# One sequence after the other in a state-space scan, with fp32 spreads over 32 rows

## What was changed

All 16 items of sequence 0 come first, then those of sequence 1; an item is two groups of the same 32 channels' quarter `q`. dt, u, b and c are computed for sequence 0 ahead of the loop and for sequence 1 in items 3 to 8 of it. dt and u are spread in fp32 straight from the 32 rows of the quarter, no parts, no moves; the spread of u for an item alternates with that of dt for the next one, which sits on the next 32 rows. The batches of the reduction are four items of two groups. x is loaded in two halves. The reduction, scale and reciprocal of the FFN weights move from ahead of the loop into item 4. One read instead of five is VectorE's. The two products that keep TensorE busy in each item from 22 on go; those after the loop use a zeroed operand.

```diff
-ITEMS = [[(g, 0), (g, 1)] for g in range(WHOLE)]
-ITEMS += [[(g, s), (g + 1, s)] for s in range(NSEQ) for g in range(WHOLE, NG, 2)]
+ITEMS = [(gl, q, s) for s in range(NSEQ) for gl in range(0, NGL, 2) for q in range(QD)]
-VEC_READS = (3, 5, 7, 24, NI - 1)
+VEC_READS = (NI - 1,)
...
-            sp.dma_start(first[:, :], first_in).then_inc(s_first, 16)
-            sp.dma_start(mat[:, W_B:W_ID + 1, :], mats[:, W_B:W_ID + 1, :]).then_inc(s_bc, 16)
+            sp.dma_start(first[:, 0:F_X + SEQ], first_in[:, 0:F_X + SEQ]).then_inc(s_first, 16)
+            sp.dma_start(mat[:, W_B:W_ID, :], mats[:, W_B:W_ID, :]).then_inc(s_bc, 16)
+            sp.dma_start(first[:, F_X + SEQ:], first_in[:, F_X + SEQ:]).then_inc(s_x1, 16)
+            sp.dma_start(ident, mats[:, W_ID, :]).then_inc(s_id, 16)
+            sp.dma_start(red[:, :], red_in).then_inc(s_red, 16)
             sp.dma_start(wq[:, :], wq_in).then_inc(s_wq, 16)
...
 # VectorE, ahead of the loop
-            dve.wait_ge(s_wq, 16)
-            nc.vector.tensor_reduce(wam[:, :], blocks(wq[:, :]), AX.X, ALU.max,
-                                    apply_absolute_value=True).then_inc(w_steps, 1)
...
+            positive(0)
+            first_b_c()
+            first_dt_u()
...
 # VectorE, in the loop
+                if i == 4:
+                    weight_scales()
+                if i == 5:
+                    positive(1)
...
 # TensorE
+            def spread_to(o, src, i, k):
+                gl, q, s = ITEMS[i]
+                rows = slice(32 * q, 32 * q + 32)
+                return mm(o[:, k * SEQ:(k + 1) * SEQ], sel[rows, gl + k, :, :].rearrange("p d n -> p (d n)"),
+                          src[rows, seq_cols(s)])
...
             def spread_item(i):
...
-                if i >= N0 + 2:
-                    keep_warm(2, U_BANK[i % NU_BANK])
-                spread_to(bank[U_BANK[i % NU_BANK]], i, uu, part[:, 1, :, :], du3[:, 1, :, :]).then_inc(u_sp, 1)
+                for k in range(2):
+                    spread_u(i, k)
+                    if i + 1 < NI:
+                        spread_dt(i + 1, k)
...
             def keep_warm(n, b):
                 for _ in range(n):
-                    mm(bank[b][:, :], sel[:, 0, :, :].rearrange("p d n -> p (d n)"), du3[:, 0, 0, :])
+                    mm(bank[b][:, :], idle[:, 0:P], idle[:, :])
```

More of the change, by code:

```diff
@@ L41 @@
 NV = V_LOGA + NG
+F_DT, F_ID4 = NV, NV + P
+F_X = F_ID4 + 32
 (W_B, W_C, W_ID, W_FR, W_FI, W_COS, W_SIN, W_NSIN, W_K, W_V, W_R, W_O, W_CEN, W_G) = range(14)
@@ L46 @@
 (C_LAM0, C_FIRST, C_LAM, C_EPS, C_D1, C_1MK, C_1MV, C_1MR) = range(8)
-NF = 4
-NM = 8
+NGL = NG // QD
 NB, NH = 4, 8
-WHOLE = 8
-ITEMS = [[(g, 0), (g, 1)] for g in range(WHOLE)]
-ITEMS += [[(g, s), (g + 1, s)] for s in range(NSEQ) for g in range(WHOLE, NG, 2)]
+ITEMS = [(gl, q, s) for s in range(NSEQ) for gl in range(0, NGL, 2) for q in range(QD)]
 NI = len(ITEMS)
-N0 = NI - (NG - WHOLE) // 2
-BATCHES = [list(range(i, i + 4)) for i in range(0, WHOLE, 4)] + [[i, i + 1] for i in range(WHOLE, NI, 2)]
+N0 = NI // NSEQ
+BATCHES = [list(range(i, i + QD)) for i in range(0, NI, QD)]
 BATCH_OF = [b for b, items in enumerate(BATCHES) for _ in items]
@@ L70 @@
 NU_BANK = len(U_BANK)
-BC_BANK = (4, 7)
+Z_BANK, B_BC, C_BC = 1, 7, 4
 PREP_BANK = 7
@@ L82, with build @@
 G_BANK, UP_BANK = (7, 4, 0, 2), (5, 6, 1, 3)
-def build(nc, first_in, mats, wq_in, pick_in, out):
+def build(nc, first_in, mats, wq_in, red_in, out):
     with ExitStack() as ctx:
@@ L94, in sems @@
             return [sem(f"{name}{i}") for i in range(n)]
-        first = sb("first", [P, T + NV + P])
-        xt, vec, w_dt = first[:, 0:T], first[:, T:T + NV], first[:, T + NV:]
+        first = sb("first", [P, F_X + T])
+        vec, w_dt, id4, xt = first[:, 0:NV], first[:, F_DT:F_DT + P], first[:, F_ID4:F_X], first[:, F_X:]
         mat = sb("mat", [P, NW + 1, P])
@@ L101, in build @@
         wq = sb("wq", [P, WQN])
-        pick = sb("pick", [P, 92])
-        id3, red = pick[0:96, 0:32], pick[:, 32:92]
-        idle = sb("idle", [P, SEQ], BF16)
+        red = sb("red", [P, 60])
+        idle = sb("idle", [P, T], BF16)
         cst = sb("cst", [P, 8])
@@ L110, in build @@
         diag = sb("diag", [P, P])
[L111 to L113 removed]
+        sel = sb("sel", [P, NGL, DL, NST])
         biasb = sb("biasb", [P, P])
@@ L250, in tiles_of, with seq_cols @@
             return range(t0, t0 + n)
+        def seq_cols(s):
+            return slice(s * SEQ, (s + 1) * SEQ)
         def slots(a, i):
[L254 to L257, removed]
+            return a[:, seq_cols(ITEMS[i][2])].unsqueeze(1).to_broadcast([P, 2, SEQ])
         block = ctx.enter_context(nc.Block())
@@ L292, in _, with second_dt_u @@
                 nc.gpsimd.memset(seqs(a[:, :])[:, :, 0:1], 0.0).then_inc(g_prep, 1)
[L295 to L306, removed]
-            pool.wait_ge(c_ok, 1)
+            pool.wait_ge(s_first, 16)
+            nc.gpsimd.tensor_copy(sel[:, 2:, :, :], id4[:, 2 * DL:].rearrange("p (g d) -> p g d", d=DL).unsqueeze(3)
+                                  .to_broadcast([P, NGL - 2, DL, NST])).then_inc(sel_g, 1)
+            pool.wait_ge(c_ok, 1)
+            def second_dt_u():
+                c = seq_cols(1)
+                pool.wait_ge(sp_pos, 2)
+                pool.wait_ge(sp_abs, 6)
+                nc.gpsimd.tensor_tensor(dtt[:, c], pos[:, c], neg[:, c], ALU.add).then_inc(dt_ok, 1)
+                pool.wait_ge(dt_ok, 2)
+                pool.wait_ge(s_x1, 16)
+                nc.gpsimd.tensor_tensor(uu[:, c], dtt[:, c], xt[:, c], ALU.mult).then_inc(u_ok, 1)
             def read(i):
+                if i == N0:
+                    pool.wait_ge(c_ok, 2)
                 pool.wait_ge(state_ok, i + 1)
@@ L372, in _ @@
                 if i == 6:
+                    second_dt_u()
+                if i == 8:
                     pool.wait_ge(w_steps, 3)
@@ L414, in _, with softplus @@
             act.wait_ge(s_first, 16)
-            step(nc.scalar.activation(cst[:, C_LAM0:C_LAM0 + 1], vec[:, V_DECAY:V_DECAY + 1], ACT.Exp), 'decay')
-            step(nc.scalar.activation(cst[:, C_FIRST:C_FIRST + 1], vec[:, V_FIRST:V_FIRST + 1], ACT.Exp), 'first')
             step(nc.scalar.activation(asc[:, :], vec[:, V_LOGA:V_LOGA + NG], ACT.Exp), 'minus A')
-            step(nc.scalar.activation(cst[:, C_D1:C_D1 + 1], vec[:, V_D:V_D + 1], ACT.Identity, bias=1.0), 'd plus 1')
-            step(nc.scalar.activation(cst[:, C_1MK:C_1MR + 1], vec[:, V_MK:V_MR + 1], ACT.Identity, scale=-1.0, bias=1.0), '1 - mix')
+            def softplus(s):
+                c = seq_cols(s)
+                z = bank[PREP_BANK if s else Z_BANK][:, 0:SEQ]
+                act.wait_ge(z_mm, s + 1)
+                nc.scalar.activation(neg[:, c], z, ACT.Abs, bias=vec[:, V_DTB:V_DTB + 1]).then_inc(sp_abs, 1)
+                act.wait_ge(sp_abs, 3 * s + 1)
+                nc.scalar.activation(neg[:, c], neg[:, c], ACT.Exp, scale=-1.0).then_inc(sp_abs, 1)
+                act.wait_ge(sp_abs, 3 * s + 2)
+                nc.scalar.activation(neg[:, c], neg[:, c], ACT.Ln, bias=1.0).then_inc(sp_abs, 1)
@@ L420, in _ @@
+            softplus(0)
             act.wait_ge(a_prep, prepared['minus A'])
             step(nc.scalar.activation(asc[:, :], asc[:, :], ACT.Copy, scale=-1.0), 'A')
[L424 to L436, removed]
@@ L437, in _ @@
-            act.wait_ge(a_prep, prepared['d plus 1'])
-            step(nc.scalar.activation(diag[:, :], ident, ACT.Copy, scale=cst[:, C_D1:C_D1 + 1]), 'diag')
+            act.wait_ge(a_prep, prepared['A'])
             def decay(i):
@@ L444, in decay @@
                     act.wait_ge(state_ok, i - NB + 1)
-                (g0, s0), (g1, s1) = ITEMS[i]
+                gl, q, _ = ITEMS[i]
                 a, dt = seqs(av[i % NB][:, :]), seqs(bank[DT_BANK[i % 2]][:, :])
[L447 to L451, removed]
@@ L452, in decay @@
-                ins.then_inc(decay_ok, 1)
[L454 to L462, removed]
@@ new lines, in second_b_c @@
+            def second_b_c():
+                c = seq_cols(1)
+                act.wait_ge(c_mm, 2)
+                nc.scalar.activation(brep[:, c], bank[PREP_BANK][:, 0:SEQ], ACT.Identity,
+                                     bias=vec[:, V_BB:V_BB + 1]).then_inc(b_ok, 1)
+                nc.scalar.activation(crep[:, c], bank[PREP_BANK][:, SEQ:T], ACT.Identity,
+                                     bias=vec[:, V_CB:V_CB + 1]).then_inc(c_ok, 1)
+            def prep(g):
+                if g == 1:
+                    step(nc.scalar.activation(cst[:, C_D1:C_D1 + 1], vec[:, V_D:V_D + 1], ACT.Identity, bias=1.0), 'd plus 1')
+                    act.wait_ge(s_id, 16)
+                    act.wait_ge(a_prep, prepared['d plus 1'])
+                    step(nc.scalar.activation(diag[:, :], ident, ACT.Copy, scale=cst[:, C_D1:C_D1 + 1]), 'diag')
+                if g == 2:
+                    step(nc.scalar.activation(cst[:, C_LAM0:C_LAM0 + 1], vec[:, V_DECAY:V_DECAY + 1], ACT.Exp), 'decay')
```

(202 more changed lines are left out.)

75 lines of the change are left out of this document (10 added, 65 removed).

## The computation

```python
def _L0_attn_ref(x, log_A, B_w, B_b, C_w, C_b, D_skip, dt_w, dt_b):
    dt = jax.nn.softplus(jnp.einsum('bsd,ed->bse', x, dt_w) + dt_b)
    A = -jnp.exp(log_A)
    b = jnp.einsum('bsd,nd->bsn', x, B_w) + B_b
    c = jnp.einsum('bsd,nd->bsn', x, C_w) + C_b
    def step(h, inp):
        x_t, dt_t, b_t, c_t = inp
        A_bar = jnp.exp(A[None] * dt_t[..., None])
        h = A_bar * h + (dt_t * x_t)[..., None] * b_t[:, None, :]
        return (h, jnp.einsum('bdn,bn->bd', h, c_t) + D_skip * x_t)
    ...
x = _layernorm(x + _L0_attn_ref(...))   # then a Fourier layer, a time mix (RWKV), an FP4 FFN
```

## The kernel as it stood

| what | us |
|---|---|
| time, median of 3 runs | 128.14 (127.38 to 128.81) |
| the profiled execution, its own time | 127.27 |
| its span, slowest core | 125.5 |
| VectorE / TensorE / GpSimd / ScalarE busy | 99.8 / 96.5 / 74.7 / 60.9 |
| first scan starts, last scan ends | 15.00, 77.1 |
| granted TensorE clock, 36 to 58 us and 58 to 81 us | 0.66 and 0.89 of full |

### Profiler output for the unedited kernel

How to read it: one execution, slowest core, us unless ns; L and a number is a source line. 1 busy time by engine, 2 the same in 40 slices (tenths; PEclk the granted TensorE clock), 3 DMA queues, 4 the chain that set the end, 5 groups by cost and what they waited for, 6 DMA issues and landing times.

```text
span 125.5 us, 1630 instructions; the slowest of 8 cores (123.0 to 125.5 us)
## 1 busy us (share of the span) xinstructions
PE 96.5 (77%) x504; PEld 53.1 (42%) x504; DVE 99.8 (80%) x163; ACT 60.9 (49%) x176; POOL 74.7 (60%) x95
## 2 busy tenths in 40 slices
PE   6834999959658858999997686973993797897780
PEld 4302345315433413334452253641982455364570
DVE  0139459999999999996689999985999888999500
ACT  4480573742944686425356632735086713332251
POOL 2026659455868677774826975499825704676722
PEclk9998599999977985555599999998599559999768
DMA  4970032400000000000000000000000000000011
GB/s 116 210 245 10 3 81 71 96 0 5 0 3 0 3 0 0 0 8 0 0 0 0 0 0 0 5 0 0 0 0 3 3 0 0 0 5 0 0 42 42
DMA packets 2265, 2.98 MB, mean 24 GB/s; under 512 B 464, under 2 KB 1872, under 8 KB 2256
## 3 DMA queue, kind: packets, MB, share of 16 engines
q1 hardware_dynamic: 2256, 2.87, 8.7%
HBM read 1.82 MB, written 0.26 MB: 17 GB/s over the span
## 4 chain that ended last, share of the span: by engine, by line
DVE 42%; PE 30%; issue 12%; DMA 5%; POOL 4%; ACT 3%; SPq 1%; POOLq 0%; DVEq 0%
PE bank L937 29%; DVE hh L713 11%; DVE bank L705 9%; DMA wq<-in_wq 5%; DVE hp L854 3%; DVE hn L856 2%; DVE pp L722 2%; POOL rstd L326 2%; POOL ve L324 2%; DVE ham L836 1%; DVE xn L813 1%; DVE xsc L809 1%; DVE hv L832 1%; DVE rec L788 1%; ACT av L451 1%
## 5 line engine op out<-in xcount | busy, mean ns | idle before, releaser
L316 POOL TENSOR_TENSOR pp<-hh,crep 128x512 f32<-128x512 f32 x27 | 35.7, 1325 | 16.2 <-DVE hh L713 15.4
L937 PE MATMUL bank<-du,sel 96*128 96x256 bf16 (+1 forms) x147 | 32.7, 357 | 9.1 <-DVE hh L713 8.9
L713 DVE TENSOR_TENSOR_SCAN hh<-av,bank 128x512 f32<-128x512 f32 x32 | 38.6, 1209 | 0.0
L705 DVE TENSOR_TENSOR bank<-bank,brep 128x512 f32<-128x512 f32 x32 | 21.9, 683 | 5.8 <-PE bank L937 5.8
L937 PEld LDWEIGHTS bank<-du,sel 96*128 96x128 bf16 x147 | 14.0, 109 | 27.4 <-DVE hh L713 13.1
L450 ACT ACTIVATE av<-bank,asc 128x255 f32<-128x255 f32 x24 | 11.5, 477 | 17.7 <-PE bank L937 17.4
L937 PE MATMUL bank<-pp,pick 128*32 128x256 f32 x128 | 12.2, 481 | 1.0 <-DVE pp L722 1.0
L451 ACT ACTIVATE av<-bank,asc 128x255 f32<-128x255 f32 x24 | 11.4, 474 | 0.0
L448 ACT ACTIVATE av<-bank,asc 128x510 f32<-128x510 f32 x8 | 5.5, 684 | 8.7 <-PE bank L937 8.7
L937 PE MATMUL bank<-x2T,wmix 128*128 128x128 f32 (+1 forms) x36 | 7.6, 370 | 2.1 <-ACT x2T L540 2.1
L937 PE MATMUL bank<-dtt,sel 128*128 128x512 f32 x8 | 5.1, 721 | 3.8 <-DVE dtt L688 3.8
(11 more groups left out here) (157 smaller groups left out, 180.1 us busy)
## 6 DMA issues: line engine op xcount, KB each, us to landing
du<-part SPq DMA_DIRECT2D x12, 64.0 KB, 2.0
mat<-in_mats SPq DMA_DIRECT2D x1, 640.0 KB, 8.1
wq<-in_wq SPq DMA_DIRECT2D x1, 560.0 KB, 6.7
first<-in_first SPq DMA_DIRECT2D x1, 341.0 KB, 3.1
out_rows<-yo SPq DMA_DIRECT2D x4, 64.0 KB, 1.6
mat<-in_mats SPq DMA_DIRECT2D x1, 192.0 KB, 3.2
pick<-in_pick SPq DMA_DIRECT2D x1, 46.0 KB, 6.4
```

Source lines behind the costliest of these rows:

```text
L316: nc.gpsimd.tensor_tensor(seqs(pp[i % NH][:, :]), seqs(hh[i % NH][:, :]), slots(crep, i), ALU.mult).then_inc(read_g, 1)
L705: nc.vector.tensor_tensor(driven, driven, slots(brep, i), ALU.mult).then_inc(drive_ok, 1)
L713: nc.vector.tensor_tensor_scan(hh[i % NH][:, :], av[i % NB][:, :], bank[U_BANK[i % NU_BANK]][:, :], 0.0, ALU.mult, ALU.add).then_inc(state ...
L937: return nc.tensor.matmul(o, lhsT, rhs, start=start, stop=stop, **kw)
```

## On the chip

The changed kernel takes 151.29 us (150.67 to 151.5, 4 runs) against 128.25 us: ratio 1.18, interval 1.174 to 1.189. It is slower by 18%. The profiled execution took 150.67 us, its slowest core 148.8 us.

The account below looks back on a forecast made before the run. VectorE was to pace the loop of 32 scans, 1.71 us apart where nothing stops it. First scan 4 to 4.5 us earlier, first items' gaps 1 to 2 us less, the rest nil: 122.5 us, range 117.5 to 129.

Parts of the forecast that it names:

- The start: Start of the program to the first scan: the first scan was to come 4 to 4.5 us earlier.
- The rest after the loop: Stretch after the scan loop: the order is the old one, so nil change.
- The overlap: TensorE in the loop: row groups overlap in pairs, about 1.1 us an item at full clock, reduction included, inside 1.71.
- The step that failed: TensorE's clock in the loop: about 1.1 us an item was taken at full clock.
- the strongest other outcome: Loop at 1.2 GHz or no overlap: 2.1 us an item, 13 us lost, near 135 us; slower by over 1%: 0.14.
- The gaps of the first items: First items of the loop: gaps shrink by 1 to 2 us as the split and its moves go.
- The weight scales (2.1 us) and the second softplus: VectorE in the loop: they come in with about as much time as the four reads that leave, so nil.

## Looking back

### Why the prediction was wrong: the clock of the loop

The prediction was 122.5 us, 4% faster; measured were 151.29 us, 18% slower. The main cause is the granted clock of TensorE in the scan loop. Spreads over 32 of 128 rows ran with TensorE busy 22.00 of 22 us, and yet on seven of eight cores the clock stood at 0.50 from 21 us or earlier to the end of the loop at 100; at 1.2 GHz an item took 2.71 us, set by TensorE, where VectorE alone needs 1.71. The kernel before also fell to 0.50, from 47 to 63 us, and its scans mostly kept their 1.71 us there: its TensorE work mostly fitted at the low level, the new one does not. The strongest proof that the clock costs the time is the changed kernel with one burst of eight full-row fp32 products ahead of item 6: in one execution six cores kept the full clock afterwards and took 126.3 to 127.5 us, two lost it at 46 us and took 141.6; the changed kernel's cores took 147.6 to 148.8, but for one. That the form of the spreads keeps the clock low is shown by the same fp32 spreads over all 128 rows, which nearly doubles TensorE's work by ending the overlap: the clock fell in the stop of 3.9 us that TensorE makes between items 5 and 6 in both kernels (0.50 from 28 to 30 us on the slowest core), came back to 1.00 by 32 us and stayed to the end of the loop, and the kernel took 138.6 us, less than with the lighter spreads.

- **The start was right.** The first scan was to come 4 to 4.5 us earlier, by taking the weight reduction out of its way and halving the columns; it came at 10.06 us instead of 15.00, 4.9 earlier.
- **The rest after the loop was right**: nil forecast, 48.4 us before and 48.0 after.
- **The overlap was right, its size a little off.** The spread of u and that of the next dt start within 0.01 us of each other and share their time. An item was put at 1.1 us at full clock, reduction included; it is 1.06 for the spreads and 0.57 for a reduction in every second item, 1.34 in the mean. That still fits under 1.71, and where the clock was full most scans stood 1.71 us apart.
- **The step that failed is the clock.** The sum took the full level as given for TensorE's item of 1.1 us and left 1.2 GHz to the sentence on the strongest other outcome; the loop ran at 1.2 GHz. The profile before had a warning: from 47 to 63 us its clock was 0.50 with TensorE busy 15.2 of 16 us, so a busy engine was no guarantee of the high level. The new spreads use 32 rows, a third of those of the bf16 ones of that stretch.
- **The other outcome was named, but mis-priced.** At 1.2 GHz an item was put at 2.1 us, 32 times 0.4 us lost, 135 us in all. (A single product of 256 columns was put at 0.95 us, the length of its record; back to back at half clock such products start 0.85 apart, 28.16 and 29.01 us with 128-row spreads, so that was not the error.) Measured: 2.0 us of spreads, 0.5 of reductions in the mean and some preparation of later stages, 2.71 us an item from item 6 on, so 25 items stand 25 us above VectorE's pitch, not 10. The kernel before stood 1.90 us an item there, so against it they lose 20 us.
- **The gaps of the first items grew.** They were to shrink by 1 to 2 us with the split and its moves gone; from the first scan to the seventh the kernel before took 13.5 us, the changed one 21.8. Of these 8.3 us the wait of the next point is 4.7; with 128-row spreads at a clock of 1.00 up to the stop the stretch still took 19.9, so the clock is not the whole of it, and the rest stays open.
- **A wait was missed.** The weight scales (2.1 us) and the second softplus in the loop were put at nil, as they replace four reads on VectorE. VectorE's sum is indeed the same (99.8 and 99.2 us busy), but the softplus stands behind the scales, and TensorE's next spreads stand behind b and c of sequence 1, which wait for it: TensorE stood still for 3.9 us between items 5 and 6, and two scans are 6.4 us apart, 4.7 more than the pitch. With 128-row spreads, at full clock until the stop, the gap was 6.5, so this part is not the clock's.

The Trainium skill, "TensorE: Matmul & The Clock Gate", section "Part 1: The HAM clock gate", says that the default state is the throttled one and that recent activity of the array releases it. Read as busy time that rule fails here: busy for 22.00 of 22 us at 0.50. The Trainium skill, "TensorE: Matmul & The Clock Gate", section "Part 3: Packing small matmuls — row/col tiling", says that small products placed in different tiles of the array run at the same time; this trace agrees for two row groups, with starts 36.89 and 36.90.

What stays open: whether the few rows of a product or its running in a pair keeps the clock low; whether the zeros, the data type or the number made the two small products in each item so weak (no clock rise in the loop on five of eight cores when they stood in items 18 to 31); what the products that were dropped, over 96 rows of real data, would have done; and why two cores lost the clock at 46 us and six kept it until 64 to 68. TensorE stood idle for part of the time ahead of each of these falls, and hardly at all where the clock stayed (busy 23.00 of 23 us with 128-row spreads, 52.5 of 53 with the burst and a full-row product in each item), so such gaps may matter as well as the rows; no run changed the gaps alone. Whether the forecast time would have come with a full clock throughout is not shown either: the six cores with the burst took 126.3 to 127.5 us, and the kernel before 120.0 to 125.0 in that session.

### What to carry to other kernels

Packing small products on row groups makes TensorE's work shorter in columns, but it can cost the clock: price a rewrite of TensorE's stream at both levels, and ask whether the old stream still fitted at the low one. Where the old one did and the new one does not, as here, give the low level a real chance, not the tail. A burst of full-row products in a stop that is there anyway can pay for itself (143.35 us with it, 151.29 without), but look at all cores, since the slowest one counts. When work moves into a loop, check not only the sum of the engine it lands on but who waits behind it in program order.

### What the runs showed of the hardware that was not expected

- The spreads over 32 rows hold a full clock that something else brought about, yet mostly did not bring it about: 36 to 81 us at 0.50 on the slowest core of the changed kernel, but 38 to 41 us at full clock from the burst on on six cores. On one core of the changed kernel it did rise in the loop, at 60 us, behind some full-row products that left it at 0.50 on the slowest core.
- Cores of one execution with the same program can sit at different levels for tens of us: 126.3 and 141.6 us in the run with the burst, 136.5 and 167.9 in the run with two products of zeros in each item.
- The clock also fell where TensorE had only short gaps: on the one core of the changed kernel that rose, TensorE waited 0.42 and 0.58 us ahead of two items from 75 us on, and the clock fell at 78. Not every gap did that: with the burst, core 1 was busy 0.66 of the us from 32 and kept the full clock until 67.
- The first pair step of an item takes longer than the next: 0.59 us (36.89 to 37.48) against 0.42 to 0.43, at half clock. It is not the price of a change from full-row to 32-row products alone: on core 5 it takes 0.59 us too (79.02 to 79.61) where products over 32 rows stand right ahead. What it is stays open.
